# GIN aggregation with a mixture of experts: the 25 target tiles in blocks of 4, 4, 4, 4, 4, 3, 2 in place of 4, 4, 4, 4, 4, 4, 1

**Profile.** How to read it: one execution, slowest core, us unless ns; L and a number is a source line. 1 busy time by engine, 2 the same in 40 slices (tenths; PEclk the granted TensorE clock), 3 DMA queues, 4 the chain that set the end, 5 groups by cost and what they waited for, 6 DMA issues and landing times.

```text
span 1323.9 us, 18910 instructions
## 1 busy us (share of the span) xinstructions
PE 1140.8 (86%) x5370; PEld 848.8 (64%) x5371; DVE 455.5 (34%) x1607; ACT 352.0 (27%) x669; POOL 194.1 (15%) x178
## 2 busy tenths in 40 slices
PE   3566666549999999999999999999999925999996
PEld 0333333317565656656587788888888924999995
DVE  7988888841010101010102312221222251333331
ACT  0777777740111111111110010000000002443342
POOL 2001110110000000000003010202021030344443
PEclk9887887868999999999999999999999956999998
DMA  7224424456342324333187244444243183444442
GB/s 214 99 124 173 198 111 186 198 209 221 116 156 83 119 84 155 111 135 104 54 323 246 80 160 142 151 135 151 96 151 96 45 300 105 65 73 67 68 71 30
DMA packets 76081, 178.93 MB, mean 135 GB/s; under 512 B 12450, under 2 KB 51307, under 8 KB 74373
## 3 DMA queue, kind: packets, MB, share of 16 engines
q1 hardware_dynamic: 63446, 159.72, 34.5%
q0 software_dynamic: 12144, 18.61, 7.1%
q10 hardware_dynamic: 447, 0.00, 0.0%
HBM read 114.37 MB, written 64.61 MB: 135 GB/s over the span
## 4 chain that ended last, share of the span: by engine, by line
PE 74%; DVE 8%; DMA 5%; issue 5%; ACT 3%; SPq 2%; DVEq 1%; POOL 1%; POOLq 0%; ACTq 0%
PE psum L709 34%; PE psum L738 7%; PE psum L728 7%; PE psum L846 6%; PE psum L857 6%; PE psum L691 5%; DVE pick_m L978 5%; PE psum L775 3%; PE psum L720 3%; DMA out_dram<-yb,dest_i 3%; ACT strip L562 2%; PE psum L712 1%; SPq L393 1%; DMA ring<-a_d 1%; ACT psum L539 1%
## 5 line engine op out<-in xcount | busy, mean ns | idle before, releaser
L709 PE MATMUL psum<-ring,gp 128*128 128x512 f32 (+1 forms) x1400 | 325.6, 384 | 2.4 <-DVE diag_lo L1004 1.9
L709 PEld LDWEIGHTS psum<-ring,gp 128*128 128x128 f32 x1400 | 248.4, 189 | 49.8 <-issue 2.8
L691 PE MATMUL psum<-pick_m,pick_s 128*128 128x400 f16 x616 | 161.1, 419 | 95.5 <-DVE pick_m L978 46.1
L691 PEld LDWEIGHTS psum<-pick_m,pick_s 128*128 128x128 f16 x616 | 84.6, 139 | 171.5 <-issue 161.2
L709 PE MATMUL psum<-ring,xp 128*128 128x512 f32 (+1 forms) x700 | 175.1, 399 | 18.3 <-DVE diag_lo L1004 18.3
L978 DVE TENSOR_SCALAR pick_m<-col_h,key 128x400 f16<-128x400 f16 x616 | 159.8, 329 | 0.0
L709 PEld LDWEIGHTS psum<-ring,xp 128*128 128x128 f32 x700 | 126.2, 191 | 52.4 <-issue 29.5
L846 PEld LDWEIGHTS psum<-xbT,w_now 128*128 128x128 f32 x864 | 106.9, 195 | 4.8 <-ACT xbT L628 2.2
L846 PE MATMUL psum<-xbT,w_now 128*128 128x128 f32 x864 | 107.6, 279 | 1.4 <-DVE w_now L1169 0.9
L489 POOL DMA_INDIRECT out_dram<-yb,dest_i x54 | 86.7, 1606 | 140.3 <-DMA out_dram<-yb,dest_i 94.5
L1001 DVE SCALAR_TENSOR_TENSOR diag_f<-ident,scale,ring 128x128 f32<-128x128 f32 x50 | 25.2, 504 | 225.8 <-DMA ring<-a_d 224.7
(11 more groups left out here) (176 smaller groups left out, 827.6 us busy)
## 6 DMA issues: line engine op xcount, KB each, us to landing
ring<-a_d SPq DMA_DIRECT2D x60, 1280.0 KB, 5.7
a_d<-strip SPq DMA_DIRECT2D x12, 3200.0 KB, 9.0
we<-in_L_ffn_W_dram SPq DMA_DIRECT2D x2, 4096.0 KB, 23.7
xb<-rows_d SPq DMA_DIRECT2D x54, 128.5 KB, 2.1
g_d<-g_st POOLq DMA_DIRECT2D x11, 512.0 KB, 3.3
ring<-a_d SPq DMA_DIRECT2D x10, 320.0 KB, 3.3
xp_f<-in_x_dram SPq DMA_DIRECT2D x1, 3072.0 KB
xs<-in_x_dram SPq DMA_DIRECT2D x1, 3072.0 KB
```

The source lines that it names most:

```text
L691: pe.matmul(psum[:, ds(off, MC)], pick_s[:, h, :, k], pick_m[:, h, k, :], start=False, stop=False, skip_group_check=True).then_inc(items_d ...
L709: mm = pe.matmul(to[:, 0:w], of, moving, start=(s == 0 and k == 0), stop=last and not mine)
```

**Old kernel.**

| what | value |
|---|---|
| time, median of 3 runs | 1320.42 us (1318.79 to 1321.47) |
| time of the profiled execution | 1325.81 us |
| its span | 1323.9 us |
| PE / PEld busy | 1140.8 us (86%) / 848.8 us (64%) |
| DVE / ACT / POOL busy | 455.5 / 352.0 / 194.1 us |
| L709 (sums), layer 1: 700 matmuls | 175.1 us busy |
| L709 (sums), layer 2: 1400 matmuls | 325.6 us busy |
| chain that ended last: PE L709 | 34% of the span |
| sums of layer 1 | 301.2 to 669.5 us |
| sums of layer 2 | 670.0 to 1057.5 us |
| granted TensorE clock, 670 to 1058 us | 0.99 to 1.00 |

**Reference program.**

```python
n = layernorm(x)
h = n + segment_sum(n[src], dst)              # (1 + eps) * h + aggregate, eps = 0
h = relu(relu(h @ W1a + b1a) @ W1b + b1b)     # 256 -> 512 -> 512
h = (1 + eps2) * h + segment_sum(h[src], dst)
x = x + relu(h @ W2a + b2a) @ W2b + b2b       # 512 -> 512 -> 256
n = layernorm(x)                              # then 8 experts, top 2 of n @ Wg + bg
x = x + sum over the two experts of (gelu(n @ W1[e] + b1[e]) @ W2[e] + b2[e])
```

**Change tried.** The block sizes become a tuple. The last two blocks hold tiles 20 to 22 and 23 to 24, where they held 20 to 23 and 24. A block of less than four tiles is loaded with one transfer for each tile into a second view of the ring (`ring_t`), and the waits on the ring count these transfers. In the turn between the layers, `down` of the last block makes two tiles. In layer 2 the work of the last but one block takes the order of all the others, between the slices of the last block, and only the last block's follows its own sums. Elsewhere `b * BW` becomes the first tile of the block, and the last residual is stored with two transfers.

```diff
@@ -20,6 +20,7 @@
 IG = 7
 SG = 5
 BW = 4
+SIZES = (4, 4, 4, 4, 4, 3, 2)
 UB = 3
 
 
...
@@ -187,6 +188,7 @@
         w1b = at(X2 + KD * H * 4, "w1b", [P, KH, H])
         w2a = at(X2 + (KD + KH) * H * 4, "w2a", [P, KH, H])
         ring = at(RING, "ring", [P, 3, 2, SG, SW], F32R)
+        ring_t = at(RING, "ring_t", [P, 3, BW, SG, P], F32R)
         aT = at(Z3, "aT", [P, KD, BW * P])
         hT = at(Z3 + 4096, "hT", [P, KH, BW * P])
         h2T = at(Z3 + 12288, "h2T", [P, KH, BW * P])
@@ -267,10 +269,23 @@
         CP = [P] * (CB - 1) + [CLAST]
 
         def tiles_of(b):
-            return range(b * BW, min(b * BW + BW, TILES))
+            return range(sum(SIZES[:b]), sum(SIZES[:b + 1]))
 
         def width(b):
             return len(tiles_of(b)) * P
+
+        def tiles_before(b, parity):
+
+            return sum(len(tiles_of(k)) for k in range(parity, b, 2))
+
+        def loads_of(b):
+
+            return 1 if len(tiles_of(b)) == BW else len(tiles_of(b))
+
+        def ring_landed(L, b, q):
+
+            g = group_of(L, b, q)
+            return 16 * sum(loads_of(k // QG % BLKS) for k in range(g % 3, g + 1, 3))
 
         def group_of(L, b, q):
             return (L * BLKS + b) * QG + q
@@ -290,7 +305,7 @@
                     diag_upto[L_, b_, q_] = n_
 
         def strips_of(b):
-            return range(2 * b, min(2 * b + 2, STRIPS))
+            return range(tiles_of(b)[0] // 2, tiles_of(b)[-1] // 2 + 1)
 
         def staged_slot(t):
 
@@ -343,11 +358,14 @@
                 if q == 0:
                     for s in strips_of(b):
                         sp.wait_ge(strip_put[s], 16)
-                if width(b) == BW * P:
+                s0 = q * SG
+                if len(tiles_of(b)) == BW:
                     sp.dma_start(ring[:, g % 3, :, :, :].bitcast(F32),
-                                 a_d[2 * b:2 * b + 2, :, q * SG:q * SG + SG, :].rearrange("u p s d -> p u s d")).then_inc(ring_in[g % 3], 16)
+                                 a_d[2 * b:2 * b + 2, :, s0:s0 + SG, :].rearrange("u p s d -> p u s d")).then_inc(ring_in[g % 3], 16)
                 else:
-                    sp.dma_start(ring[:, g % 3, 0, :, 0:P].bitcast(F32), a_d[2 * b, :, q * SG:q * SG + SG, 0:P]).then_inc(ring_in[g % 3], 16)
+                    for j, t in enumerate(tiles_of(b)):
+                        sp.dma_start(ring_t[:, g % 3, j, :, :].bitcast(F32),
+                                     a_d[t // 2, :, s0:s0 + SG, t % 2 * P:t % 2 * P + P]).then_inc(ring_in[g % 3], 16)
 
             for s in range(STRIPS):
                 sp.wait_ge(evac, min((s + 1) * (SW // DT), ATILES) // 2)
@@ -358,11 +376,10 @@
             def put_residual(b):
 
                 sp.wait_ge(x2_made, b + 1)
-                t0, n = b * BW, len(tiles_of(b))
-                if n == BW:
-                    sp.dma_start(out[t0 * P:(t0 + n) * P, :].rearrange("(t p) d -> p t d", p=P), xs[:, t0:t0 + n, :]).then_inc(out_put, 16)
-                else:
-                    sp.dma_start(out[t0 * P:N, :], xs[0:TAIL, t0, :]).then_inc(out_put, 16)
+                t0, t1 = tiles_of(b)[0], min(tiles_of(b)[-1] + 1, FULL)
+                sp.dma_start(out[t0 * P:t1 * P, :].rearrange("(t p) d -> p t d", p=P), xs[:, t0:t1, :]).then_inc(out_put, 16)
+                if b == BLKS - 1:
+                    sp.dma_start(out[FULL * P:N, :], xs[0:TAIL, FULL, :]).then_inc(out_put, 16)
 
             for L in range(2):
                 for b in range(BLKS):
...
@@ -696,7 +713,7 @@
                 g, w, pieces = group_of(L, b, q), width(b), (xp, gp)[L]
                 F = (KD, KH)[L]
                 base = ((b % 2) * KD, (b % 2) * 4)[L]
-                pe.wait_ge(ring_in[g % 3], 16 * (g // 3 + 1))
+                pe.wait_ge(ring_in[g % 3], ring_landed(L, b, q))
                 if diag_of(b, q):
                     pe.wait_ge(diag_made, diag_upto[L, b, q])
                 for s in range(q * SG, q * SG + SG):
@@ -705,16 +722,16 @@
                         for f in range(F):
                             last = s == TILES - 1 and k == 1
                             to, of = bank[base + f], pieces[:, s, k, f * P:f * P + P]
-                            moving = (ring[:, g % 3, :, s % SG, :] if w == BW * P else ring[:, g % 3, 0, s % SG, 0:P])
+                            moving = (ring[:, g % 3, :, s % SG, :] if w == BW * P else ring_t[:, g % 3, 0:w // P, s % SG, :])
                             mm = pe.matmul(to[:, 0:w], of, moving, start=(s == 0 and k == 0), stop=last and not mine)
                             if mine:
-                                j = s - b * BW
+                                j = s - tiles_of(b)[0]
                                 mm = pe.matmul(to[:, j * P:j * P + P], of, diag_lo[:, (L * BLKS + b) % 2, j, :], start=False, stop=last)
                 mm.then_inc(ring_used, 1)
 
             def up_product(b):
                 pe.wait_ge(aT_out, (b + 1) * KD)
-                pe.wait_ge(g_lo, b * BW)
+                pe.wait_ge(g_lo, tiles_of(b)[0])
                 for m in range(KH):
                     for k in range(KD):
                         mm = pe.matmul(bank[4 + m][:, 0:width(b)], w1a[:, k, m * P:m * P + P], aT[:, k, 0:width(b)],
@@ -732,7 +749,7 @@
             def down_product(b, js):
                 pe.wait_ge(mid_out, (b + 1) * KH)
                 for j in js:
-                    if b * BW + j >= TILES:
+                    if j >= len(tiles_of(b)):
                         continue
                     for k in range(KH):
                         mm = pe.matmul(bank[4 + j], h2T[:, k, j * P:j * P + P], w2a[:, k, :], start=(k == 0), stop=(k == KH - 1))
@@ -761,7 +778,7 @@
                     down_product(b, (2, 3))
                     sums(L, nb, 4)
                 else:
-                    down_product(b, (0,))
+                    down_product(b, (0, 1))
                     for q in range(2, QG):
                         pe.wait_ge(gp_in[q], 16)
                         if q == QG - 1:
@@ -786,7 +803,7 @@
 
             def gate(b):
                 n = len(tiles_of(b))
-                pe.wait_ge(xn2_out, min((b + 1) * 2, 2 * BLKS - 1))
+                pe.wait_ge(xn2_out, sum(-(-k // 2) for k in SIZES[:b + 1]))
                 for j in range(n):
                     for k in range(KD):
                         mm = pe.matmul(bank[(b % 2) * 4][:, j * E:j * E + E], gT[:, j, k, :], wg[:, k, :],
...
@@ -814,19 +831,8 @@
                 sums(1, b + 1, 3)
                 place(b)
                 sums(1, b + 1, 4)
-            b = BLKS - 2
-            pe.wait_ge(slots_made, b)
-            sums(1, b + 1, 0)
-            out_product(b)
-            for q in range(1, QG):
-                sums(1, b + 1, q)
-            turn_rows(b)
-            out_product(b + 1)
-            gate(b)
-            turn_rows(b + 1)
-            place(b)
-            gate(b + 1)
-            place(b + 1)
+            for step_ in (out_product, turn_rows, gate, place):
+                step_(BLKS - 1)
 
             def turn_x(m, c):
                 u = c % UB
@@ -994,10 +1000,11 @@
 
                 g = group_of(L, b, q)
                 if diag_of(b, q):
-                    v.wait_ge(ring_in[g % 3], 16 * (g // 3 + 1))
+                    v.wait_ge(ring_in[g % 3], ring_landed(L, b, q))
                 for t in diag_of(b, q):
-                    j = t - b * BW
-                    here = ring[:, g % 3, j // 2, t % SG, (j % 2) * P:(j % 2) * P + P]
+                    j = t - tiles_of(b)[0]
+                    here = (ring[:, g % 3, j // 2, t % SG, (j % 2) * P:(j % 2) * P + P] if len(tiles_of(b)) == BW
+                            else ring_t[:, g % 3, j, t % SG, :])
                     then(v.scalar_tensor_tensor(out=diag_f[:, :], in0=ident[:, :], scalar=scale[:, L:L + 1], in1=here.bitcast(F32),
                                                 op0=ALU.mult, op1=ALU.add))
                     then(v.tensor_copy(here, diag_f[:, :]))
...
@@ -1101,27 +1108,19 @@
 
             v.tensor_scalar(real[:, :], row_of[:, :], float(TAIL), None, ALU.is_lt)
             then(v.tensor_copy(upto[:, 0, :], region[:, :]))
-            for b in range(BLKS - 2):
-                diag(1, b + 1, 1)
-                diag(1, b + 1, 2)
+            for b in range(BLKS):
+                if b < BLKS - 1:
+                    diag(1, b + 1, 1)
+                    diag(1, b + 1, 2)
                 add_residual(b)
                 norm_block(b)
-                diag(1, b + 1, 3)
-                diag(1, b + 1, 4)
+                if b < BLKS - 1:
+                    diag(1, b + 1, 3)
+                    diag(1, b + 1, 4)
                 pick_block(b)
-                diag(1, b + 2, 0)
+                if b < BLKS - 2:
+                    diag(1, b + 2, 0)
                 place_block(b)
-            b = BLKS - 2
-            for q in range(1, QG):
-                diag(1, b + 1, q)
-            add_residual(b)
-            norm_block(b)
-            add_residual(b + 1)
```

(31 more changed lines are left out.)

**Outcome.** The edit cost 0.6% of the run time.

The kernel after takes 1330.11 us (median of 5 runs, 1326.15 to 1331.41) against 1320.42 us, a ratio of 1.006 (95% interval 1.005 to 1.0071): slower by 0.6%, and by 9.7 us or 0.7% between the two medians.

A forecast was written before the change was run, and what follows sets the result against it. TensorE was taken to bound the kernel where the blocks act. Sums -15.7, waiting between the layers +17.4, gating +1.5 and the end -1 gave about +2 us: 1322 us, range 1311 to 1333; slower 0.45, faster 0.33, same 0.22.

The forecast's parts named there:

- Waiting between the layers: Between layers 1 and 2: late loads of staged pieces delay layer 2's block 1 by 25.8 us, 17.4 of them new waiting.
- four waits: Between the layers: slices three, four, five start late at about +48, +62, +74 us; block 1 awaits its diagonal until +87.
- The bias addition holds the diagonal: Before layer 2's block 1: GpSimd's 13.96 us bias addition holds VectorE's diagonal and ends near +87 us, where block 1 starts.
- The start of layer 2: Where layer 1's sums are copied out and layer 2 begins: the forecast named no wait here.
- The sums: Last two blocks, both layers: 337 to 285 ns per weight tile, 300 x 52 ns, removing 15.7 us, 5.2 in layer 1.
- The rival, in which 256 columns would take 216 ns: Sums of the last block: 256 columns at plain float32's 216 ns would add 30 us, giving 1352; no separate chance given.
- Layer 2 and the end: Layer 2: shorter sums, less gating hidden in the last block, +1.5 us, and about 1 us saved at the end.
- this order: Last blocks of layer 2: gating hidden less, +1.5 us; block 5's residual and gating done earlier, saving about 1 us.

**Why the prediction was right in direction and range, and where its sum was off.**

The forecast was 1322 us (1311 to 1333), slower being the likeliest; measured were 1330.11 us against 1320.42, a ratio of 1.006 (1.005 to 1.0071).

**The main cause.** The regrouping moves tile 23 of layer 1 into the last block. The pieces of the hidden state of tiles 13 to 23 are staged through DRAM, and SyncE loads none of them before the last has been stored, so that loads which had been issued at 678.5 us, under the first sums of layer 2, are issued at 698.6 us, when TensorE already needs them. With the old blocks in layer 1 and the new ones in layer 2 the kernel took 1313.8 us, so the new blocks of layer 1 cost 16.3 us net. With the old blocks everywhere and only those loads held back until the third dense product of layer 1's last block was done it took 1339.8 us, 18.6 us more than before. With the change whole and the pieces of tiles 13 to 19 loaded without waiting for tile 23 it took 1317.8 us, 12.3 us less than the change as made. The rival, that the turn between the layers is bound by its transfers whenever they start, expected under 3 us in the last two and is out.

**Waiting between the layers: predicted 17.4 us, measured 18.0 for that part, the size right in part by luck.** From the end of the third dense product of layer 1 (697.46 us) to the first sums of layer 2's second block (744.7 us) there are 47.2 us for three slices of five source tiles, worth 27.4 us at full clock, so 19.8 us are lost; before, it was 1.7 us (701.59 to 730.72 us). Counted from the end of layer 1's sums at 654.9 us, the forecast had the loads at +43, the last of the three slices at +74, the end of GpSimd's bias addition and with it the second block at +87; the trace has +43.7, +78.3, +89.0 and +89.8. The forecast made four waits carry the whole. The trace has three, of 6.18, 3.60 and 4.05 us, 13.8 us together. The fourth, some 4 us for a diagonal that the bias addition holds back, did not come, since the last slice was still running; in its place stand slices slowed by the clock, which took 11.20, 10.68 and about 11.4 us in place of 9.1. The granted clock was 1.00 ahead of the first wait, 0.50 at the start of each of the three slices and 1.00 again by 709, 723 and 739 us. The Trainium skill describes this pattern in "TensorE: Matmul & The Clock Gate", section "HAM oscillation — how this bites in real kernels": a wait for a transfer between two groups of matmuls sends the clock back to its low level. By that rule the trace agrees, with 0.50 behind the waits of 6.18, 3.60 and 4.05 us.

**The bias addition holds the diagonal: right for VectorE.** GpSimd's addition ran from 730.03 to 743.89 us, and VectorE's diagonal operation, some 0.35 us when undisturbed, took 7.80 us and ended 0.15 us behind it. The Trainium skill has the reason in "SBUF — State Buffer", section "Who interferes with whom": a VectorE instruction with two inputs in SBUF and a GpSimd instruction that reads SBUF exclude each other. Both are so here, and the 7.80 us agree. TensorE waited 1.88 us for the diagonal in the kernel before and lost nothing by it in the kernel after.

**The start of layer 2: predicted nothing, measured 1.9 us, and more in two other kernels.** ScalarE copies out layer 1's last sums before layer 2 can begin. With the new blocks it must first round tile 22 into a staging area of two tiles, and waits 9.63 us until tile 20's store has landed. TensorE is idle for 2.38 us, where it was 0.52 us. In the profiled execution of the kernel after the clock held through this wait. In two other kernels with the same blocks in layer 1 the wait was 2.61 and 2.79 us, the clock fell behind it, and the first slice of layer 2 took 15.70 and 14.54 us in place of 13.01.

**The sums: predicted -15.7 us, measured -13.2.** The forecast scaled the 512-column time of one matmul, 228 ns, in proportion: 171 ns for 384 columns and 114 ns for 256. Measured were 173 and 120 ns. The saving is 44 ns, not 52, for each of 300 weight tiles: 2.5 us less. The rival, in which 256 columns would take 216 ns and the kernel 1352 us, did not come true.

**Layer 2 and the end: predicted -10 us in all, measured -7.4.** That is the kernel with the new blocks in layer 2 alone, 1313.8 against 1321.2 us, with an interval from 5.5 to 10.3 us faster: 8.8 us of sums saved, and some probably given back for the turning and gating that now stand between the last slices, which was not measured by itself. The forecast had 10.5 saved, 1.5 given back and 1 gained at the end.

**The step that failed is the sizing of these terms, and one term that was put at nothing.** For the new blocks of layer 1 the forecast had 17.4 - 5.2 = +12.2 us, and the pair of kernels that differ in them gives +16.3; for layer 2 it had -10, and the measurement gives -7.4, with the -10 still inside its interval. So +2 became +9, near the 9.7 us between the medians. In the traces, from block 3's third product in layer 1, ahead of the blocks that changed, to the second block of layer 2, the kernel after takes 15.4 us more than the kernel before, 3.2 more than forecast: 0.8 are the smaller saving in the sums, 1.9 the wait at the start of layer 2, and about 0.6 the longer waiting behind it. The last 0.9 us up to 16.3 stay open. The profiled execution ran 2.2 us below its median, and the low clock at the start of layer 2, which it escaped and two kernels with the same layer 1 did not, would cover them; whether the timed runs had it is not shown.

**A part that looked harmless and was not.** In layer 2 the work on the last but one block now stands between the slices of the last, and the forecast gave this order almost no price. With a last block of two tiles the traces show none: TensorE waits 0.29 us for the rows, and 40 sums of 256 columns keep 4.8 to 4.9 us. With the old one-tile block the same order alone took 1340.2 against 1322.3 us: the 128-column sums behind a short wait ran at the low clock, 8.74 us for 40 in place of 4.77. The wider last block with the old order was not tried.

**What to carry to other kernels.**

Before tiles are regrouped for the matrix engine, ask for each consumer which tile is produced last, and what waits for all tiles at once: one wait on a full count made the kernel 9.7 us slower, and with the loads waiting for the tiles of their own slice it was 3.4 us faster than before. Ask the same of a small staging area: which store must land before the next tile can be rounded, and what stands behind that on the same engine. A hidden load that comes late costs its own wait, the waits of all that is queued behind it, and the clock of the matmuls after each: here 13.8 us of waits and about 6 us of slower matmuls. Regrouping can be done in one layer and not in the other; here that was the fastest kernel measured, 1313.8 us.

**What the runs showed of the hardware.**

- The time that one float32r matmul adds in a row of them, each with new weights, is not in proportion to its columns: 109 ns for 128, 120 for 256, 173 for 384 and 228 for 512, all at a granted clock of 1.00. Going from 256 to 128 columns saves only 11 ns.
- The clock can stay at 1.2 GHz while the profile shows TensorE as fully busy. With only the order of the last blocks changed, it fell at about 1045 us behind a stretch in which TensorE was busy for 6.36 of 8 us. 113 sums of 128 columns, with short gating matmuls between them, then ran at about 215 ns each until 1073 us, the clock at 0.50 from 1046 us on, and it had not risen when TensorE next waited at 1076 us. In the kernel before, 153 such matmuls in a row, behind wide ones and without a wait, kept 1.00 and 111 ns. Behind the waits between the layers the 512-column sums were back at 1.00 within the slice (started at 703.64, 718.45 and 733.18, at 1.00 in the stretches from 709, 723 and 739 us). That the width makes this difference is suggested by the comparison and was not tried by itself.
- A short wait does not always cost the clock. At the start of layer 2 the same blocks kept 1.00 behind a wait of 2.38 us in one kernel, and in two others the granted clock was 0.70 and 0.77 in the 5 us around waits of 2.61 and 2.79 us.
